# A wavelet kernel on TensorE: the waits for a free PSUM bank move from instructions of their own onto the first matmul of each range

## The edit

In both functions the wait for a free bank, until now an instruction of its own ahead of the range, becomes a condition on the first matmul of the range. It applies to 157 of the 160 ranges of `channels` and to 156 of the 160 ranges of `rows_columns`, 313 in all. The semaphores and their values are the same. The waits for data (`x_loaded`, `front_loaded`, `mc_ready`, and `z_ready` at the head of `rows_columns`) stay instructions of their own.

```diff
                 g = c_count(b, k, j) - 1
-                if g >= BANKS_C:
-
-                    before = unit_of(g - BANKS_C)
-                    if before[:2] == (0, 1):
-                        pe.wait_ge(z_first, before[2] + 1)
-                    else:
-                        pe.wait_ge(z_ready, z_count(*before))
+                before = unit_of(g - BANKS_C) if g >= BANKS_C else None
                 for n in range(PRODUCTS[j]):
                     q = PRODUCT0[j] + n
                     for at in range(0, P, HALF):
                         mm = nc.tensor.matmul(ps_c[g % BANKS_C][at:at + HALF, n * N2:(n + 1) * N2],
                                               x_ring[v % RING][0:KC, q * P + at:q * P + at + HALF],
                                               mc_full[b % 2][0:KC, :], start=True, stop=True)
+                        if n == 0 and at == 0 and before:
+
+                            if before[:2] == (0, 1):
+                                mm._wait_ge(z_first, before[2] + 1)
+                            else:
+                                mm._wait_ge(z_ready, z_count(*before))
                 mm.then_inc(c_done, 1)
...
                 g = hw_count(b, n, j) - 1
-                if g >= BANKS_HW:
-
-                    pe.wait_ge(added, g - BANKS_HW + 1)
                 step = HALF if in_halves(b, n, j) else P
                 for i in range(WIDTHS[j]):
                     for at in range(0, P, step):
                         mm = nc.tensor.matmul(ps_hw[g % BANKS_HW][at:at + step, i * OWN:i * OWN + N1],
                                               z[:, FIRST[j] + i, at:at + step], m_hw[:, (n + 1) % 2, :],
                                               start=i == 0, stop=i == WIDTHS[j] - 1, skip_group_check=True)
+                        if i == 0 and at == 0 and g >= BANKS_HW:
+
+                            mm._wait_ge(added, g - BANKS_HW + 1)
                 mm.then_inc(hw_done, 1)
```

## What the kernel has to compute

```python
def _recon_axis(s, w, h0, h1, axis):        # inverse wavelet step, 8 taps
    P = (h0.shape[0] - 2) // 2 + 1
    x = jnp.moveaxis(jnp.stack([s, w]), axis + 1, -1)
    x = jnp.concatenate([x[..., x.shape[-1] - P:], x], axis=-1)[..., 1:]
    up = jnp.stack([jnp.zeros_like(x), x], axis=-1).reshape(x.shape[:-1] + (-1,))
    up = jnp.pad(up, [(0, 0)] * (up.ndim - 1) + [(0, 1)])
    return jnp.moveaxis(_corr_valid(up[0], h0) + _corr_valid(up[1], h1), -1, axis)

def _gn(v, G=32, eps=1e-5):                 # group norm over H, W and 8 channels
    g = v.reshape(B_, H_, W_, G, C_ // G)
    m, s = mean(g, (1, 2, 4)), var(g, (1, 2, 4))
    return ((g - m) / jnp.sqrt(s + eps)).reshape(v.shape)

def reference(x, h):                        # x: 4 x 256 x 256 x 256 f32, h: 8 taps
    h0, h1 = h[::-1], sign * h
    out = _gn(x)
    for axis in (1, 2, 3):
        s, w = jnp.split(out, 2, axis=axis)
        out = _recon_axis(s, w, h0, h1, axis)
    return x + out
```

## The kernel as it stood

| | us |
|---|---|
| median of 3 runs | 424.85 |
| lowest and highest | 422.59, 425.99 |
| span of the profiled execution, slowest core | 422.1 |
| spans of all 8 cores | 413.9 to 422.1 |
| TensorE matmul busy | 360.7 (85%) |
| TensorE weight load busy | 348.7 (83%) |
| VectorE busy | 243.2 (58%) |
| ScalarE busy | 196.2 (46%) |

### Profiler output for the unedited kernel

One profiled execution on the slowest core, in us unless ns is written; L12 is line 12 of the kernel. 1 busy time (PEld: TensorE's weight loads), 2 busy tenths in 40 slices (PEclk: granted clock), 3 DMA queues, 4 the chain that ended last, 5 costly groups with the idle time before them and its releaser, 6 DMA issues.

```text
span 422.1 us, 14790 instructions; the slowest of 8 cores (413.9 to 422.1 us)
## 1 busy us (share of the span) xinstructions
PE 360.7 (85%) x6116; PEld 348.7 (83%) x6116; DVE 243.2 (58%) x535; ACT 196.2 (46%) x376; POOL 20.3 (5%) x42
## 2 busy tenths in 40 slices
PE   0000999999998989989999988999988989999996
PEld 0000988999998989989889987999988889999996
DVE  2788647997563519976555429876565412333343
ACT  0010066444445595433437694244437496554561
POOL 0000300000000000000000000000000000000000
PEclk9999999999998999999999999999999999999999
DMA  7999999999999979999999999999996473666525
GB/s 203 323 333 340 314 326 332 323 321 344 279 318 317 309 261 297 339 351 300 326 296 263 331 288 304 331 326 324 333 321 223 127 269 116 236 227 235 209 104 200
DMA packets 17922, 119.47 MB, mean 283 GB/s; under 512 B 2496, under 2 KB 3008, under 8 KB 6976
## 3 DMA queue, kind: packets, MB, share of 16 engines
q1 hardware_dynamic: 13392, 86.01, 66.4%
q0 software_dynamic: 4464, 32.51, 18.9%
HBM read 84.95 MB, written 33.55 MB: 281 GB/s over the span
## 4 chain that ended last, share of the span: by engine, by line
PE 79%; SPq 7%; issue 5%; DMA 4%; DVE 3%; ACT 1%; POOL 1%; DVEq 0%; ACTq 0%; POOLq 0%
PE ps_hw L416 51%; PE ps_c L393 27%; DMA masks_sb<-masks 4%; SPq L286 3%; DVE records L526 2%; SPq L288 2%; ACT z L479 1%; SPq L293 1%; PE ps_stat L355 0%; SPq L294 0%; POOL taps_sb L329 0%; DVE resid L657 0%; DVE z L640 0%; PE ps_stat L370 0%; POOL taps_sb L326 0%
## 5 line engine op out<-in xcount | busy, mean ns | idle before, releaser
L416 PE MATMUL ps_hw<-m_hw,z 128*64 128x112 f32 (+1 forms) x3212 | 241.4, 266 | 9.2 <-issue 8.7
L416 PEld LDWEIGHTS ps_hw<-m_hw,z 128*64 128x64 f32 (+1 forms) x3212 | 224.3, 153 | 15.5 <-issue 10.8
L479 ACT ACTIVATE z<-ps_c 64x448 f32<-64x448 f32 (+1 forms) x310 | 157.1, 507 | 156.2 <-PE ps_c L393 152.3
L657 DVE TENSOR_TENSOR resid<-ps_hw,resid 128x496 f32<-128x496 f32 (+2 forms) x160 | 99.2, 620 | 147.3 <-PE ps_hw L416 145.4
L393 PE MATMUL ps_c<-mc_full,x_ring 115*64 115x96 f32 x2816 | 142.4, 247 | 6.9 <-issue 3.7
L393 PEld LDWEIGHTS ps_c<-mc_full,x_ring 115*64 115x64 f32 x2816 | 129.9, 137 | 11.7 <-issue 10.4
L526 DVE BATCH_NORM_STATS2 records<-x_ring 128x6 f32<-128x512 f32 (+1 forms) x192 | 113.8, 636 | 11.0 <-DMA x_ring<-x 10.8
L347 POOL DMA_DIRECT2D out<-resid x31 | 16.7, 537 | 346.4 <-DVE resid L661 346.4
L355 PE MATMUL ps_stat<-shares,ones 128*128 128x18 f32 (+1 forms) x16 | 3.3, 290 | 29.8 <-DVE shares L568 29.8
L355 PEld LDWEIGHTS ps_stat<-shares,ones 128*128 128x128 f32 x16 | 2.8, 222 | 30.3 <-issue 29.8
L424 PE MATMUL ps_hw<-ones 128*128 128x128 f32 x64 | 10.5, 341 | 10.8 <-DVE records L526 10.8
(11 more groups left out here) (27 smaller groups left out, 23.9 us busy)
## 6 DMA issues: line engine op xcount, KB each, us to landing
resid<-resid_in SPq DMA_DIRECT2D x32, 1024.0 KB, 15.6
out<-resid POOLq DMA_DIRECT2D x31, 1024.0 KB, 11.6
x_ring<-x SPq DMA_DIRECT2D x18, 1408.0 KB, 12.9
x_ring<-x SPq DMA_DIRECT2D x6, 896.0 KB, 11.0
x_ring<-x SPq DMA_DIRECT2D x8, 640.0 KB, 20.0
x_extra<-extra SPq DMA_DIRECT2D x4, 1200.0 KB, 19.1
x_ring<-x SPq DMA_DIRECT2D x6, 768.0 KB, 18.6
x_ring<-x SPq DMA_DIRECT2D x8, 512.0 KB, 17.4
```

The source lines that it names most:

```text
L416: mm = nc.tensor.matmul(ps_hw[g % BANKS_HW][at:at + step, i * OWN:i * OWN + N1], z[:, FIRST[j] + i, at:at + step], m_hw[:, (n + 1) % 2, :] ...
L479: ins = nc.scalar.activation(to[:, :, q, :], src[q * 64:q * 64 + 64, 0:n * CO].rearrange("p (n c) -> p n c", c=CO), ACT.Copy)
L657: ins = nc.vector.tensor_tensor(r, src[:, 0:size], r, ALU.add)
```

## Measured

Run time went down by 1.3%.

The changed kernel took 419.14 us (median of 6 runs, 414.13 to 420.26) against 423.93 us for the kernel before (6 runs): a ratio of 0.987, 95% interval 0.9827 to 0.9914. It is faster by 1.3%. Measured again on two different chips, the ratio was 0.9844 (0.9796 to 0.9891) and 0.9923 (0.9892 to 0.9954).

The account below looks back on a forecast made before the run. TensorE was taken to bound the kernel, busy 42.94 of 45 us and 68.29 of 70 us in two stretches. The sum was 424.85 - 3, about 422 us, 8 times in 10 between 415 and 427.

Parts of the forecast that it names:

- the likeliest case: Whole kernel: time within 1% of the kernel before, chance 0.52; faster by over 1% had 0.36, slower 0.12.
- The step that boundaries between ranges cost some 30 ns and a third of it is the wait: TensorE between ranges: 313 boundaries of 30 ns, 9.4 us at most; a third, 3 us, taken as the saving.
- The step that the bank waits hardly ever hold TensorE: TensorE's bank waits: ScalarE is named for only 1.6 us, in 3 waits; the large gaps are issue, 8.7 us.
- The step that fewer instructions trim the issue gaps by 2.5%, 0.3 us: TensorE's instruction stream: 313 of over 12,000 instructions removed, 2.5%, should trim the issue gaps by 0.3 us.
- The strongest way to the other side: First matmul of each range: its condition keeps weight loads from being pulled ahead, 40 ns each, 12.5 us, ending at 437 us.

## Afterwards

### Why the prediction was right in its number and wrong in its terms

The time forecast was 422 us, in a range of 415 to 427, with no change beyond 1% as the likeliest case; measured were 419.14 us, faster by 1.3%. The range held; the likeliest case was not the one that came, and two terms of the sum were wrong. The sum also started from 424.85 us, the median of the first three runs of the kernel before; beside the changed kernel it had 423.93 us. The forecast saving of 3 us stands against 4.8 us.

**Main cause.** TensorE resumes sooner from the bank waits that really wait, since the wait rides on the matmul (is a condition on it) and no longer stands ahead of it as an instruction of its own. With most of the residual's traffic left out, so that hardly a stall or a wait for data remained, the changed kernel took 407.25 us for 410.17, 2.9 us less: 2.5 us of pace and 0.4 us of stalls. The run of four channel ranges that holds such a wait took 3.01 us for 3.10. There are 18 such runs and 3 changes of image with the same saving, 1.9 us; the other 0.6 us of pace are not placed. The 2.9 us are the part of the 4.8 us that is shown.

The second effect is on the stalls in which TensorE has no instructions to run (on the slowest core before, all 11 of them end 1.05 to 1.56 us after a packet of instructions has landed). They got shorter, but under full traffic waits for VectorE's additions, late behind the residual's loads, took their place. These are means of the 8 cores after 60 us, in us, from one profiled execution each:

| kernel | stalls | waits for the additions | together |
|---|---|---|---|
| before | 8.5 | 0.3 | 8.7 |
| changed | 4.9 | 3.9 | 8.8 |
| changed, on two other occasions | 5.5, 6.3 | 1.0, 2.2 | 6.5, 8.5 |
| channel products' waits alone riding, two measurements | 7.9, 6.8 | 3.7, 4.0 | 11.6, 10.7 |
| rows' and columns' waits alone riding | 6.6 | 3.7 | 10.3 |

So in the traces of the main measurement the shorter stalls gained nothing net; in the two repeats they gained 2.3 and 0.3 us, with ratios of 0.984 and 0.992. How much of the 4.8 us they are is not shown.

**The step that boundaries between ranges cost some 30 ns and a third of it is the wait.** Wrong. Where the bank is free, a satisfied standing wait costs the pace nothing that the trace can show: with the rows and columns' waits alone made to ride, 40 records of whole tiles and 24 of halves took 5.95 us as before, and with five satisfied waits put inside each range the pieces with free banks still took 5.95, 1.15 and 0.83 us. Only the run of four channel ranges, behind the true wait, was longer with these five, 3.13 to 3.19 us for 3.01. The sum of 3 us came out near the 2.9 us of pace by chance.

**The step that the bank waits hardly ever hold TensorE.** Wrong, and this was the mis-read row. The prediction took the list of waits, 1.6 us in 3, for all of them, and noted a gap of 0.06 us, "perhaps a wait that ended just then", without counting how often it comes. It comes in each strip that does four channel ranges in a row, because ScalarE needs two copies of about 0.54 us per range and TensorE 0.83 us, with three banks. In the changed kernel the profile names ScalarE for 16 such waits of the weight loads, 3.6 us in all on one core. A range whose bank is just being freed cost 0.09 us more with a standing wait (3.10 us for the run of four ranges) than with a riding one (3.01 us). At the same spot the weight load started 1.20 us after ScalarE's burst of copies began before the change, and 1.14 us after. The Trainium skill, Perfetto Trace Analysis, section Tensor Engine Instruction, describes a wait queue in which a matmul stands with its semaphore while the sequencer is free for the next instruction; a shorter resume agrees with that, but no run here looks into the queue.

**The step that fewer instructions trim the issue gaps by 2.5%, 0.3 us.** Mis-sized by a factor of ten: 8.5 us fell to 4.9, so 3.6 us. Not all of that need come from the count, for TensorE now also waits for data, and instructions can have arrived meanwhile. The cleanest sight of the count is the stretch from 60 to 138 us, where nearly no wait for data intervenes: 1.38 us of stalls before, 0.07 after, and 1.74 with 313 satisfied waits added to the changed kernel. The gaps are not in proportion to the instructions. Our reading, not tested by itself, is that a stall is what is left when a block of instructions comes later than the stream before it lasts; a few per cent more time between blocks then comes off every late one in full, and makes some vanish. With 313 and with 1565 satisfied waits added to the changed kernel the stalls were 10.5 and 25.1 us per core and the times 431.08 and 456.45 us: 11.7 ns of stall for one more instruction between these two, and 17.9 ns from the changed kernel to the first. The rest of the 25 us between the two times is mostly clock: the mean granted clock fell from 0.995 to 0.972, some 10 us, an estimate.

The prediction had no term for what the shorter stalls would meet: the waits for the residual's additions, 3.9 us per core for 0.3.

**The strongest way to the other side,** that the condition on the first matmul holds back its weight load and costs 40 ns at each boundary, did not happen: all pieces with free banks kept their length.

**What stays open.** The gain isn't the sum of its halves. With the channel products' waits alone riding, the kernel took 425.66 us against 425.2 for the kernel before, ratio 1.000, while the whole change on the same chip had 0.992; with the other half alone the ratio was 1.001. The first of these has the better pace, but stalls and waits for the additions together are 1.5 to 2.8 us above the kernel before in both halves (the table), and the channel half lost another 1.5 to 1.9 us to a lower clock, an estimate from its mean granted clock of 0.990 for 0.994 and 0.995. Part of this sits at one place. The channel half has a stall of 1.5 to 4.3 us at the start of the last image, on 7 of 8 cores in one measurement and 4 of 8 in another, the longest one read followed by about 6 us at half clock; the other half has it on 5 of 8 cores; the kernel before and the changed one have none there. From the traces it looks as if the place where a block of instructions ends matters as much as the number of blocks; this was read and not tried, as no run moved the blocks without changing their number. For the same reason it stays open why 313 satisfied waits added back made 10.5 us of stalls, where the kernel before, with as many instructions, has 8.5. How far the 1.3% depends on that luck isn't settled either, with 0.8 and 1.6% in the repeats; the 2.9 us of the runs with little traffic don't depend on it, but under full traffic some of them can be lost to late data.

### What to carry to other kernels

Count how often a small gap recurs before calling it small: the same 0.07 us ahead of the same range in every strip is a real wait, and letting it ride on the instruction that needs it saves its resume time, here 0.09 us a time. Where an engine is almost always busy and issues matmuls of some 40 to 120 ns while the DMA queues are full, its instruction stream is itself a load that can be late; look for issue gaps that end a little over 1 us after a packet of the instruction queue, and try taking instructions out. Then add up all waits of the engine and not the stalls alone, for one can take the other's place. When halves of a change don't add up, compare where in the program the stalls fall and the granted clock, and measure the pace in a variant with little traffic.

### What the runs showed of the hardware

- A satisfied standing wait on TensorE's queue was free in execution where banks were free (pieces of 5.95, 1.15 and 0.83 us with none and with five more waits per range), and cost 0.12 to 0.18 us per run of four channel ranges behind a true wait, for five more in each range. In stalls it cost 11.7 to 17.9 ns each with the DMA engines 95% busy (60 to 340 us). With 65 MB moved instead of 119.5 MB, the engines were about half busy and the stalls under 0.5 us per core for the same instructions.
- A bank wait that really waited cost 0.09 us more as a standing instruction than as a condition on the matmul (3.10 us for 3.01).
- Stalls at fetches ended 1.05 to 1.56 us after the packet of instructions had landed (11 gaps on one core).
- After a stall of 4.0 us the granted clock stood at 0.50 for about 6 us more, at full load, so that the stall cost some 3 us beyond its own 4.0, an estimate.
